# Two attention layers and two expert layers: scores five tiles ahead, small work in other places, eleven mask copies as DMAs

**Profile.** One profiled execution on the slowest core, in us unless ns is written; L12 is line 12 of the kernel. 1 busy time (PEld: TensorE's weight loads), 2 busy tenths in 40 slices (PEclk: granted clock), 3 DMA queues, 4 the chain that ended last, 5 costly groups with the idle time before them and its releaser, 6 DMA issues.

```text
span 674.1 us, 16818 instructions; the slowest of 8 cores (663.8 to 674.1 us)
## 1 busy us (share of the span) xinstructions
PE 631.2 (94%) x6754; PEld 473.2 (70%) x6754; DVE 447.7 (66%) x853; ACT 465.0 (69%) x621; POOL 517.8 (77%) x345
## 2 busy tenths in 40 slices
PE   5899999999999999989998997999999978889997
PEld 4456777767777777767776675787777777757886
DVE  5687666666665665654788755446666777789944
ACT  3697777778777665765876675657776977646633
POOL 6589889889888876886898897769997744758820
PEclk9999999999999999999999999899999999969999
DMA  8689999999999999999999999999999983334000
GB/s 249 190 165 217 216 238 182 225 210 246 227 223 214 206 239 180 169 249 227 232 209 245 206 233 193 233 194 251 239 223 198 225 195 117 74 75 174 2 1 4
DMA packets 370477, 128.04 MB, mean 190 GB/s; under 512 B 354432, under 2 KB 360928, under 8 KB 370016
## 3 DMA queue, kind: packets, MB, share of 16 engines
q1 hardware_dynamic: 358304, 105.20, 83.3%
q10 hardware_dynamic: 12096, 21.77, 12.6%
HBM read 36.43 MB, written 0.11 MB: 54 GB/s over the span
## 4 chain that ended last, share of the span: by engine, by line
PE 51%; DMA 13%; POOL 11%; DVE 9%; issue 8%; SPq 4%; ACT 3%; POOLq 0%; DVEq 0%; ACTq 0%
PE ps L774 17%; PE ps L635 7%; PE ps L637 7%; PE ps L636 6%; DMA W<-work 4%; DMA W<-third_probabilities 4%; DMA W<-W 3%; POOL third_probabilities L583 3%; POOL W L583 3%; PE ps L975 3%; POOL work L583 3%; SPq L426 3%; PE ps L1020 2%; DVE tile_score_maxima L1449 2%; PE ps L953 2%
## 5 line engine op out<-in xcount | busy, mean ns | idle before, releaser
L1449 DVE TENSOR_REDUCE tile_score_maxima<-ps 128x1 f32<-128x1500 f32 x112 | 192.4, 1718 | 144.3 <-PE ps L637 144.3
L774 PE MATMUL ps<-context_rows,W 128*128 128x128 bf16 (+1 forms) x2688 | 251.2, 220 | 11.3 <-DMA W<-work 5.4
L774 PEld LDWEIGHTS ps<-context_rows,W 128*128 128x128 bf16 (+1 forms) x2688 | 211.1, 96 | 19.6 <-issue 10.4
L774 PE MATMUL ps<-context_rows_low,W 128*128 128x128 bf16 x1344 | 165.4, 218 | 0.0
L1134 ACT ACTIVATE work<-ps,minus_maxima 128x1500 f32<-128x1500 f32 x75 | 113.2, 1509 | 67.3 <-DVE minus_maxima L1456 67.3
L583 POOL TENSOR_TENSOR work<-work 128x1500 bf16<-128x1500 f32 x38 | 116.2, 3057 | 31.0 <-ACT work L1144 26.0
L583 POOL TENSOR_TENSOR third_probabilities<-third_probabilities 128x1500 bf16<-128x1500 f32 x37 | 112.4, 3038 | 35.8 <-ACT third_probabilities L1144 32.4
L774 PEld LDWEIGHTS ps<-context_rows_low,W 128*128 128x128 bf16 x1344 | 130.2, 97 | 5.9 <-issue 1.4
L635 PE MATMUL ps<-context_T,queries_outputs 128*128 128x500 bf16 x336 | 128.7, 383 | 1.8 <-DVE rcol L1514 1.6
L583 POOL TENSOR_TENSOR W<-work,x_rows 128x1500 bf16<-128x1500 f32 x37 | 112.7, 3045 | 20.8 <-ACT x_rows L1144 15.1
L637 PE MATMUL ps<-context_T,queries_outputs 128*128 128x500 bf16 x336 | 128.5, 382 | 0.0
(11 more groups left out here) (279 smaller groups left out, 926.5 us busy)
## 6 DMA issues: line engine op xcount, KB each, us to landing
context_rows<-in_ctx_rows ACTq DMA_DIRECT2D x42, 256.0 KB, 4.0
context_T<-in_ctx_T ACTq DMA_DIRECT2D x42, 250.0 KB, 4.3
W<-in_W SPq DMA_DIRECT2D x3, 768.0 KB, 6.0
M_N_split<-in_V SPq DMA_DIRECT2D x1, 2048.0 KB, 8.1
context_rows<-in_ctx_rows SPq DMA_DIRECT2D x6, 256.0 KB, 7.9
context_T<-in_ctx_T SPq DMA_DIRECT2D x6, 250.0 KB, 7.3
queries_outputs<-M_N_split SPq DMA_DIRECT2D x32, 46.9 KB, 2.1
W<-in_W SPq DMA_DIRECT2D x5, 256.0 KB, 5.1
```

The costliest lines, as they stand in the source:

```text
L774: last = pe.matmul(outputs_of(tau), v[0:n, a, c, :], cx_part(b % 2, low, slice(C * c, C * (c + 1)))[0:n], start=a + c + low == 0, stop=a = ...
L1449: dve.tensor_reduce(m_raw[:, tau % 4:tau % 4 + 1], scores_of(tau), mybir.AxisListType.XY, ALU.max, negate=True).then_inc(sem("m_raw"), 1)
```

**Starting point.**

- median of 3 runs: 678.55 us (677.26 to 704.35)
- profiled execution, its own time: 675.84 us
- its span, slowest of 8 cores (core 4): 674.1 us
- spans of all cores: 663.8 to 674.1 us
- PE busy: 631.2 us, 94%
- POOL busy: 517.8 us, 77%
- ACT busy: 465.0 us, 69%
- DVE busy: 447.7 us, 66%
- DMA, q1: 358,304 packets, 105.20 MB, 83.3% of 16 engines
- PE in the chain that ended last: 51%, DMA 13%, POOL 11%, DVE 9%

**Reference program.**

```python
x = x + tanh(g_xattn[0]) * cross_attention_16_heads_of_64(layernorm(x), ctx)
x = x + tanh(g_ffn[0]) * experts_pick_tokens(layernorm(x))      # 8 experts, sigmoid router, top 224 tokens each, gelu
x = x + tanh(g_xattn[1]) * cross_attention_16_heads_of_8(layernorm(x), ctx, mask)
x = x + tanh(g_ffn[1]) * tokens_pick_experts(layernorm(x))      # top 2 of 8, softmax weights, silu gate
```

**Modification.**

- LEAD goes from 4 to 5, and the turned halves get a fourth buffer (`TURNS`).
- ScalarE does the small work of the slots and the output halves between its exponentials and the high half. VectorE does it, one tile later, ahead of the row maxima. The GpSimd low halves of the context come one tile earlier in the count and ahead of the probabilities' low half.
- Two semaphores are split so that a slot is released when its bank has been read. The last four sigmoid pieces take four tiles instead of two.
- Five expert weights, loaded before between the transposes of tiles 52 to 80, are loaded behind the last transpose.
- Eleven of 16 mask copies (four and seven, all of VectorE's) become DMAs from SBUF to SBUF, and key rows wait for all of them.
- ScalarE's wait on all low halves of the second attention's queries stands behind the first shift.

```diff
-LEAD = 4
+LEAD = 5
 RING = 3
+TURNS = 4
-               "project": ("g_x1", 1), "mean": ("g_sq", 1), "var": ("g_sd", 1), "router": ("g_ez", 1)}
+               "project": ("g_read", 1), "mean": ("g_centred", 1), "var": ("g_sd", 1), "router": ("g_ez", 1)}
-             108: (("sigmoid", 1, 0), ("sigmoid", 1, 1)), 109: (("sigmoid", 1, 2), ("sigmoid", 1, 3))}
+             108: (("sigmoid", 1, 0),), 109: (("sigmoid", 1, 1),), 110: (("sigmoid", 1, 2),), 111: (("sigmoid", 1, 3),)}
-CT_LOW, CX_LOW = (-1, 0, 1), (3, 4, 5)
-W1_EARLY = {52: 0, 59: 1, 66: 2, 73: 3, 80: 7}
+CT_LOW, CX_LOW = (-2, -1, 0), (2, 3, 4)
+W1_FIRST = (0, 1, 2, 3, 7)
-MASK_BY_VECTOR = {TILES - 3: ((0, 0), (0, 1)), TILES - 2: ((0, 2), (0, 3))}
-MASK_LAST = tuple((1, j) for j in (0, 1, 3, 4, 5, 6, 7))
+MASK_BY_DMA = ((0, 1, 2, 3), (0, 1, 3, 4, 5, 6, 7))
...
@@ SyncE
                 sp.wait_ge(sem("p_hi"), tau + 1)
-                if tau >= RING:
-                    sp.wait_ge(sem("pv_mm"), tau - RING + 1)
-                sp.dma_start_transpose(turned[tau % RING][:, 0], prob_rows[tau % RING][0]).then_inc(sem(f"turned_hi{tau % RING}"), 16)
+                if tau >= TURNS:
+                    sp.wait_ge(sem("pv_mm"), tau - TURNS + 1)
+                sp.dma_start_transpose(turned[tau % TURNS][:, 0], prob_rows[tau % RING][0]).then_inc(sem(f"turned_hi{tau % TURNS}"), 16)
...
-                if tau in W1_EARLY:
-                    sp.wait_ge(sem("fold_lo"), 8)
-                    sp.wait_ge(sem("ob_mm"), 1)
-                    e = W1_EARLY[tau]
-                    sp.dma_start(W1[:, e], W1_d[:, e]).then_inc(sem("ld_W1"), 16)
-
+
+            sp.wait_ge(sem("fold_lo"), 8)
+            sp.wait_ge(sem("ob_mm"), 1)
+            for e in W1_FIRST:
+                sp.dma_start(W1[:, e], W1_d[:, e]).then_inc(sem("ld_W1"), 16)
...
+            sp.wait_ge(sem("g_proj"), OWN_PART)
+            sp.wait_ge(sem("shift_ones"), 1)
+            sp.wait_ge(sem("mbias"), 1)
             for b in range(OWN_B):
-                sp.wait_ge(sem(f"ks_mask{b}"), T1)
+                if b:
+                    sp.wait_ge(sem("rows_turned"), 1)
+                for j in MASK_BY_DMA[b]:
+                    sp.dma_start(ks[0:KS_ROWS, b, j], mask_rows[0:KS_ROWS, :]).then_inc(sem("masks_moved"), 16)
+
+            sp.wait_ge(sem("ks_mask"), STEPS1 - sum(map(len, MASK_BY_DMA)))
+            sp.wait_ge(sem("masks_moved"), 16 * sum(map(len, MASK_BY_DMA)))
+            for b in range(OWN_B):
                 sp.wait_ge(sem("kv_lo"), 3 * (b + 1))
...
@@ ScalarE, loop over g
                 if tau < TILES:
                     exponentials(tau)
+                if g >= 2 and g % 2 == 0:
+                    outputs_high(g // 2 - 1)
+                if g >= 1 and g % 2 and g // 2 in SLOTS:
+                    use_slot(g // 2)
+                if tau < TILES:
                     probabilities_high(tau)
...
-                if g >= 2 and g % 2 == 0:
-                    outputs_high(g // 2 - 1)
-                if g >= 1 and g % 2 and g // 2 in SLOTS:
-                    use_slot(g // 2)
...
+            shift(0)
             act.wait_ge(sem("qs_lo"), T1 // 2)
-            shift(0)
...
@@ VectorE, loop over g
+                rest_of(g - 1)
+                alone(g)
                 if 2 <= g + LEAD < TILES:
                     raw_maxima(g + LEAD)
                     minus_maxima(g + LEAD)
...
-                if g >= 2 and g % 2 == 0:
-                    outputs_low(g // 2 - 1)
-                if g >= 1 and g % 2 and g // 2 in SLOTS:
-                    use_slot(g // 2)
-                alone(g)
-                for part in MASK_BY_VECTOR.get(g, ()):
-                    copy_mask(part)
-
+            rest_of(TILES)
...
-            copy_mask(MASK_LAST[0])
             group("sigmoid", OWN_GROUP, 0, 1)
...
-            for part in MASK_LAST[1:]:
-                copy_mask(part)
             dve.wait_ge(sem("gate_rows"), 1)
```

More of the change, by code:

```diff
@@ L71 @@
              104: (("inverse", 1, 0), ("inverse", 1, 1)), 105: (("inverse", 1, 2), ("inverse", 1, 3)), 106: (("scale", 1, 0),),
-             108: (("sigmoid", 1, 0), ("sigmoid", 1, 1)), 109: (("sigmoid", 1, 2), ("sigmoid", 1, 3))}
+             108: (("sigmoid", 1, 0),), 109: (("sigmoid", 1, 1),), 110: (("sigmoid", 1, 2),), 111: (("sigmoid", 1, 3),)}
 PIECES = 4
-MASK_AT, KEEP_AT, KEEP_ROWS_AT, LANES_AT, MOVE_AT = 0, 4, 12, 40, 76
+MASK_AT, KEEP_AT, KEEP_ROWS_AT, LANES_AT, MOVE_AT = 0, 4, 12, 40, 78
 LOWS = 3
 CT_LOAD, CX_LOAD = (0, 1, 2), (4, 5, 6)
-CT_LOW, CX_LOW = (-1, 0, 1), (3, 4, 5)
-W1_EARLY = {52: 0, 59: 1, 66: 2, 73: 3, 80: 7}
+CT_LOW, CX_LOW = (-2, -1, 0), (2, 3, 4)
+W1_FIRST = (0, 1, 2, 3, 7)
 LOW_T, LOW_X = NK // LOWS, KC * C // LOWS
@@ L221, in flamingo @@
         third = sb("third_probabilities", [P, NK + 4 + 2 * HALF_ROW])
+        fourth = sb("fourth_turned", [P, 2 * HALF_ROW])
         prob_f = [work[:, NK * k:NK * (k + 1)] for k in range(2)] + [third[:, 0:NK]]
@@ L227, in flamingo @@
         turned = [v.bitcast(BF16).rearrange("p (a c r) -> p a c r", a=2, r=P) for v in
-                  (W1_flat[:, 2048:2048 + 2 * HALF_ROW], W2_flat[:, 0:2 * HALF_ROW], W2_flat[:, 2 * HALF_ROW:4 * HALF_ROW])]
+                  (W1_flat[:, 2048:2048 + 2 * HALF_ROW], W2_flat[:, 0:2 * HALF_ROW], W2_flat[:, 2 * HALF_ROW:4 * HALF_ROW], fourth[:, :])]
         tmp, picked, hid = (work[:, TOK * k:TOK * (k + 1)] for k in range(3))
@@ L404, in _ @@
             sp.dma_start(mask_i, mask_d).then_inc(sem("ld_mask"), 16)
-            sp.dma_start(foreign_first[:, :], earlier_d.broadcast_to([P, NB])).then_inc(sem("ld_first"), 16)
+            sp.dma_start(foreign_first[:, :], earlier_d.broadcast_to([P, NB])).then_inc(sem("ld_mask"), 16)
             sp.wait_ge(sem("r_rows"), 2)
@@ L423, in _ @@
                 sp.wait_ge(sem("p_hi"), tau + 1)
-                if tau >= RING:
-                    sp.wait_ge(sem("pv_mm"), tau - RING + 1)
-                sp.dma_start_transpose(turned[tau % RING][:, 0], prob_rows[tau % RING][0]).then_inc(sem(f"turned_hi{tau % RING}"), 16)
+                if tau >= TURNS:
+                    sp.wait_ge(sem("pv_mm"), tau - TURNS + 1)
+                sp.dma_start_transpose(turned[tau % TURNS][:, 0], prob_rows[tau % RING][0]).then_inc(sem(f"turned_hi{tau % TURNS}"), 16)
                 sp.wait_ge(sem("p_lo"), tau + 1)
-                sp.dma_start_transpose(turned[tau % RING][:, 1], prob_rows[tau % RING][1]).then_inc(sem(f"turned_lo{tau % RING}"), 16)
-                if tau in W1_EARLY:
-                    sp.wait_ge(sem("fold_lo"), 8)
-                    sp.wait_ge(sem("ob_mm"), 1)
-                    e = W1_EARLY[tau]
-                    sp.dma_start(W1[:, e], W1_d[:, e]).then_inc(sem("ld_W1"), 16)
+                sp.dma_start_transpose(turned[tau % TURNS][:, 1], prob_rows[tau % RING][1]).then_inc(sem(f"turned_lo{tau % TURNS}"), 16)
+            sp.wait_ge(sem("fold_lo"), 8)
+            sp.wait_ge(sem("ob_mm"), 1)
+            for e in W1_FIRST:
+                sp.dma_start(W1[:, e], W1_d[:, e]).then_inc(sem("ld_W1"), 16)
             sp.wait_ge(sem("pv_mm"), TILES - 2)
@@ L527, in move_foreign @@
                 c0, n = GROUPS[i]
-                pool.wait_ge(sem("ld_first"), 16)
+                pool.wait_ge(sem("ld_mask"), 32)
                 pool.wait_ge(sem("sig"), PIECES * (i + 1))
@@ L575, in _ @@
             for g in range(1 - LEAD, TILES):
[L576 to L593, removed]
                 piece = low_piece(g, CT_LOW)
@@ L599, in _ @@
                     context_rows_low(*piece)
+                tau = g + LEAD - 1
+                if tau < TILES:
+                    pool.wait_ge(sem("p_hi"), tau + 1)
+                    if tau >= RING:
+                        pool.wait_ge(sem(f"turned_lo{(tau - RING) % TURNS}"), 16 * ((tau - RING) // TURNS + 1))
+                    hi, lo = (rows[:, 0:NK] for rows in prob_rows[tau % RING])
+                    pool.tensor_tensor(lo, prob_f[tau % RING], hi, ALU.subtract).then_inc(sem("p_lo"), 1)
+                if g == MOVE_AT:
+                    move_foreign(0)
+                if g == KEEP_ROWS_AT:
+                    pool.wait_ge(sem("mbias"), 2)
+                    pool.wait_ge(sem("p_lo"), tau + 1)
+                    pool.memset(mask_rows[SHIFT_ROW:SHIFT_ROW + 3, :], 1.0).then_inc(sem("shift_ones"), 1)
+                    pool.wait_ge(sem("shift_ones"), 1)
+                    link(pool.tensor_scalar(keep[:, 1:2], keep[:, 0:1], 0.0, None, ALU.is_ge))
+                    pool.tensor_scalar(repk[:, :], rep[:, :], keep[:, 1:2], None, ALU.mult).then_inc(sem("repk"), 1)
             pool.wait_ge(sem("p_lo"), TILES)
@@ L767, in outputs @@
                     pe.wait_ge(sem(name), k + ahead)
-                v = turned[tau % RING]
+                v = turned[tau % TURNS]
                 for a, ready in enumerate(("turned_hi", "turned_lo")):
-                    pe.wait_ge(sem(f"{ready}{tau % RING}"), 16 * (tau // RING + 1))
```

(22 more changed lines are left out.)

**After the run.** The edit cost 16.7% of the run time.

The changed kernel took 790.39 us (median of 4 runs, 789.6 to 793.51). Against the kernel before that is a ratio of 1.1668, 95% interval 1.1611 to 1.1725: 113 us slower.

A forecast was written before the change was run, and what follows sets the result against it. TensorE was taken to set the time through the tiles, with at most 16.6 us of waits to win; 6 + 2.5 + 2 = 10.5 us off about 677.5 gave 667 us, range 660 to 677.

The forecast's parts named there:

- The step that failed: Before the second attention: the eleven mask DMAs have until the first key rows (570.78), read about 15 us later; no loss counted.
- The opposite case that I named: Mask DMAs at 75 GB/s take 47 us from 556 us, key rows 17 us late: 688 us; slower by over 2% 0.06.
- The gain in the tiles: Before the last tiles: turned probabilities and scaled outputs come sooner, 6 us won of 13; around the last tiles about 2.5 us.
- The 2 us behind the tiles: Sum over the experts: without six mask copies (6.26 us) it ends about 580.9, not 583.03, limited by the last Gelu.
- The late weight loads: Five expert weight loads behind the last transpose have until the first key rows (570.78); no loss counted.

**Why the prediction was wrong.**

Forecast were 667 us (660 to 677), about 10 us less than before; measured were 790.39. The main cause is the row count of the eleven mask copies. Each moves 107 rows, 107 is prime, and each copy went to one of the 16 DMA engines (6.4% of their time): 3.53 MB at 24 GB/s, 148.1 us, while the first key rows waited and TensorE stood still for 121.8 us. With 112 rows in each copy and no other difference the kernel took 673.7 us.

- **The step that failed** was "the eleven mask DMAs have until the first key rows (570.78), and those again about 15 us before they are read". On the strength of that slack the sum put the copies at nothing; it never asked how 107 rows are dealt out to the engines. Nothing shown of the kernel before told it, as its large loads had 128 rows. Copies of 107 rows ran at 25 GB/s with 6.4% of the engines' time, one sixteenth. Copies of 112 rows ran at 259 GB/s on 16 engines, 111 rows (3 x 37) at 75 GB/s with 19.2%, and 109 rows (prime) at 26 GB/s with 6.4%; the kernels took 673.7, 708.2 and 805.7 us. For these four row counts the number of engines is the largest divisor of the row count that is at most 16.
  The Trainium skill, DMA: Bandwidth & Descriptors, section Why a DMA increments its semaphore by 16 and not by 1, says that such a DMA takes the largest number up to 16 that divides the slowest dimension on both sides, with 127 partitions on one engine as an example. By that rule 107 and 109 rows get one engine, 111 three and 112 sixteen; the traces here agree with all four (6.4%, 6.4%, 19.2% and 102.4% of 16 engines' time).
- **The opposite case that I named** had the right shape and the wrong size: key rows held back by slow copies, at 75 GB/s, 47 us of copies, 688 us in all. The rate on one engine was three times lower and the copies three times longer. I had taken 75 GB/s from the key rows, which are small DMAs of 16 rows of 3,000 bytes. Three of them are issued every 1.92 us, which is 75 GB/s, and the engines are busy for only 34.5% of the time (571 to 590 us, before). So that rate is that of the issues, and says nothing of a copy of 107 rows.
- **The gain in the tiles** (6 us, with 2.5 us more around the last ones) was right in its mechanism and about right in its size. The forecast was that turned tiles would no longer come late and scaled outputs would come sooner: as medians of the eight cores, TensorE's waits for turned tiles between 60 and 540 us fell from 5.2 us to none, those for scaled outputs from 6.0 to 3.6 us. On the slowest core the tiles end 5.2 us earlier (558.5 to 553.3 us), on the median core 9 us (554.45 to 545.5 us); TensorE's idle time between 60 and 550 us on the slowest core fell from 16.6 to 9.6 us. In the profiled executions of the four kernels that differ from the changed one only in the mask copies, the median core ended them between 544.65 and 550.1 us, but the slowest at 553.9, 555.0, 561.3 and 568.0 us, twice later than before; as the metric takes the slowest core, not all of the gain reaches it. About 2 us are given back at the start, which the sum left out: TensorE is busy for 86.2 of the first 100 us where it was 88.1 (medians of the eight cores); that this comes from the five tiles of scores ahead of the first outputs is likely, but no run shows it. How much each part of the change brings (the fifth tile, the fourth buffer, the small work moved) was not separated.
- **The 2 us behind the tiles** (six VectorE copies gone, 6.26 us) were about 0.5. The last Gelu was not the next limit; the product that makes the token gates by row (L934) was. TensorE does it in the midst of the experts' work, and VectorE waited 5.58 us for it in the time that the copies had filled. With the copies back on VectorE and all the rest kept, the kernel took 672.4 us, no longer than with 112-row DMAs (673.7).
- **The late weight loads**, which the prediction put at nothing, cost nothing that shows: all were issued by 551.7 us, and the kernels with the copies back on VectorE and with 112 rows (672 and 674 us) carry them.

So, without the slow copies, the change is worth 0.7% (ratio 0.9931, interval 0.9894 to 0.9967), about 5 us of the 10.5 forecast. The kernel with the copies back on VectorE measured about the same (0.9952, 0.9899 to 1.0004).

**What to carry to other kernels.**

Before work moves to a DMA, divide its row count: a multiple of 16 (112 here) gives all the engines, a prime above 16 (107 and 109 here) gives one. Padding the copy with rows that nobody reads (107 to 112) costs little and here took 117 us off. A DMA that others wait for on the same queue is also a barrier: price it by the engines that it gets, not by the rate of other DMAs of the kernel. And before a copy on an engine is counted as lost time, look for what would end the next instruction's wait if it were gone.

**What was not expected of the hardware.**

- One engine alone copied 3,000-byte rows from SBUF to SBUF at 24 to 26 GB/s and three at 75 GB/s, but sixteen at 259 GB/s: 16 GB/s each. The copies took up to 23.5 us, in part beside weight loads, where seven rows per engine at the single engine's pace make 9.7.
- The queue that issues runs only a little ahead of a single slow engine: the eleven issues, 9.66 us in all with 112 rows, took 120.53 us with 107. The last of them began 36.6 us before its copy landed (663.36 to 699.95), where one copy takes 13.5 us, so the work of two to three copies was then still to be done.
- In the long wait TensorE's granted clock was 0.50, the 1.2 GHz level, and it came back to 2.4 GHz only behind the first work. Windows of the changed kernel, core 7 (window, its length, busy time by engine, granted clock, DMA share, GB/s):

```profile
590.00:703.00 113.00, 0.00 (x0) 0.00 (x0) 0.00 (x0) 0.00 (x0) 0.00 (x0) 0.50 0.07 26
703.00:710.00 7.00, 5.42 (x31) 3.61 (x32) 5.26 (x11) 3.34 (x8) 0.00 (x0) 0.50 0.36 79
710.00:720.00 10.00, 9.57 (x86) 6.90 (x85) 9.14 (x21) 5.06 (x13) 5.25 (x8) 0.66 0.33 72
720.00:740.00 20.00, 19.62 (x253) 15.85 (x251) 19.80 (x45) 11.99 (x32) 16.69 (x19) 1.00 0.51 158
```

  What that costs cannot be read here. From the first of these scores to the end it took 84.9 us on this core and 86.1 on the slowest before (medians of the cores: 85.2 and 85.8), but the kernels without the long wait fall to the lower level in this stage too: the kernel before had 0.67, 0.50 and 0.55 in the three stretches of 4 us from 592 to 604 us.
- The cores of one execution differ more than the change is worth. The tiles of one and the same stage ended between 542.9 and 553.3 us on the eight cores of the changed kernel, and between 542.7 and 568.0 us in the run with 109 rows. The metric takes the slowest. What such a core waits for is in part the turned tiles: between 60 and 540 us TensorE waited 10.6 us for them on the core that ended at 568.0 us, and not at all on the one that ended at 542.7; in the kernel before it was 8.4 us on the core that ended last (558.5) and 1.9 us on the first (548.2). The same core with 109 rows waited 8.2 us more for exponentials. Why this falls on one core and not on another stays open.
